# The order of operations in a software-pipelined delta-rule stage, changed on four engines

**Profiler page.** One profiled execution on the slowest core, in us unless ns is written; L12 is line 12 of the kernel. 1 busy time (PEld: TensorE's weight loads), 2 busy tenths in 40 slices (PEclk: granted clock), 3 DMA queues, 4 the chain that ended last, 5 costly groups with the idle time before them and its releaser, 6 DMA issues. The chain is left out here.

```text
span 4013.7 us, 93357 instructions
## 1 busy us (share of the span) xinstructions
PE 3861.3 (96%) x29128; PEld 2165.5 (54%) x29128; DVE 3249.9 (81%) x6996; ACT 3053.0 (76%) x9828; POOL 1037.9 (26%) x1653
## 2 busy tenths in 40 slices
PE   6999999999999999999999999997899999998999
PEld 5566666666666666666666666665723333332555
DVE  6888888888888888888888888886588888884332
ACT  3888888888888888888888888886547777777221
POOL 1333333333333333333333333333221000000121
PEclk7999999999999999999999999998979999999999
DMA  2110110111101111011110111100221101010000
GB/s 86 28 35 29 32 37 27 32 32 32 37 27 32 32 32 37 26 33 32 32 37 23 35 32 32 37 22 24 48 64 19 20 17 16 16 16 1 6 6 11
DMA packets 144223, 117.82 MB, mean 29 GB/s; under 512 B 58961, under 2 KB 120401, under 8 KB 143730
## 3 DMA queue, kind: packets, MB, share of 16 engines
q1 hardware_dynamic: 144114, 116.44, 10.9%
HBM read 74.55 MB, written 6.29 MB: 20 GB/s over the span
## 5 line engine op out<-in xcount | busy, mean ns | idle before, releaser
L1977 ACT ACTIVATE probs<-s_ps 128x512 f32<-128x512 f32 x1024 | 555.0, 598 | 221.1 <-PE s_ps L1911 191.5
L2044 DVE TENSOR_REDUCE row_max<-m_ps 128x1 f32<-128x1024 f32 x512 | 609.1, 1217 | 83.7 <-PE m_ps L1900 83.6
L1292 POOL TENSOR_TENSOR gated<-o,z_silu 128x512 f32<-128x512 f32 x128 | 162.5, 1269 | 1605.5 <-DVE o L1162 1590.8
L1055 DVE SCALAR_TENSOR_TENSOR conv<-raw,taps,conv 128x512 f32<-128x512 f32 x768 | 549.7, 743 | 0.0
L593 PE MATMUL bank<-h_res,w_qkv 128*128 (+1 forms) x1024 | 509.3, 620 | 11.0 <-DMA w_qkv<-in_L_attn_W_qkvz 8.9
L1111 DVE COPY_PREDICATED z_neg<-block_masks_sb,bank 128x512 f32<-128x512 int32 x512 | 373.3, 729 | 147.0 <-PE bank L671 136.8
L932 ACT ACTIVATE r_blk<-bank 32x128 f32<-32x128 f32 x1536 | 406.4, 265 | 13.6
L1911 PE MATMUL s_ps<-raw 75*128 75x512 bf16 x1024 | 310.3, 383 | 4.2 <-ACT probs L1977 3.5
L1900 PE MATMUL m_ps<-raw 72*128 72x512 bf16 x1024 | 285.6, 395 | 16.4 <-PEq L1401 8.0
L768 PE MATMUL bank<-w_out,o_t 128*128 (+1 forms) x1024 | 277.6, 394 | 0.8 <-ACT o_t L981 0.8
L645 PE MATMUL bank<-w_z,h_in 128*128 128x256 f32 x1024 | 278.1, 394 | 0.0
(11 more groups left out here) (289 smaller groups left out, 8479.3 us busy)
## 6 DMA issues: line engine op xcount, KB each, us to landing
h_in<-h_res SPq DMA_DIRECT2D x128, 256.0 KB
decay<-gate_sums SPq DMA_DIRECT2D x128, 256.0 KB, 3.4
raw<-qk_rows SPq DMA_DIRECT2D x288, 32.0 KB
w_qkv<-in_L_attn_W_qkvz SPq DMA_DIRECT2D x16, 512.0 KB
w_z<-in_L_attn_W_qkvz SPq DMA_DIRECT2D x16, 256.0 KB
w_out<-in_L_attn_W_out SPq DMA_DIRECT2D x16, 256.0 KB
qk_rows<-qk_parts SPq DMA_DIRECT2D x16, 192.0 KB, 2.3
raw<-qk_rows SPq DMA_DIRECT2D x144, 16.0 KB
```

What stands on the lines that cost most here:

```text
L1055: dve.scalar_tensor_tensor(conv[j][:, a], src, w, conv[j][:, a], ALU.mult, ALU.add).then_inc(dve_conv, 1)
L1977: act.activation(probs[slot % 2][:, h, :], ring(u, p, ("s", slot, h))[:], ACT.Exp, scale=float(HD) ** -0.5).then_inc(exp, 1)
L2044: dve.tensor_reduce(row_max[hq][:, t % 16:t % 16 + 1], m_ps[t % 2][:], AX.X, ALU.max).then_inc(red, 1)
```

**Starting point.**

| what | value |
|---|---|
| time, median of 3 runs | 4012.85 us (4011.04 to 4014.82) |
| the profiled execution | 4015.54 us, span 4013.7 us |
| busy in the whole span | PE 3861.3 us (96%), DVE 3249.9 (81%), ACT 3053.0 (76%), POOL 1037.9 (26%) |
| busy in 1200 to 2200 us, in the delta stage | PE 984.8 us, DVE 885.4, ACT 865.4, POOL 329.6 |
| granted TensorE clock in that stretch | 1.00 |

**Computes.**

```python
q = _l2norm(q); k = _l2norm(k)                  # q, k, v: silu of a 4-tap convolution of h @ W_qkvz
G = jnp.cumsum(gc, -1)
diff = G[..., :, None] - G[..., None, :]
M = jnp.where(strict, bc[..., :, None] * jnp.exp(diff) * (kc @ kc.T), 0.0)
A = jnp.where(incl, scale * jnp.exp(diff) * (qc @ kc.T), 0.0)
Tinv = solve_triangular(I + M, I, lower=True)
...
def step(S, xs):
    u = u0_ - w_ @ S
    o = A_ @ u + qd_ @ S
    S = jnp.exp(gC_) * S + kd_.T @ u
    return (S, o)
...
xg = o * jax.nn.silu(z)
xg = xg * jax.lax.rsqrt(jnp.mean(xg * xg, -1, keepdims=True) + 1e-06) * norm_weight
return xg.reshape(B, T, -1) @ W_out
```

**Change tried.** Every engine keeps its operations and buffers. TensorE takes turn_v right behind level_block(4), then project_b ahead of level_pair, and project_z(0) behind grow_pair; two waits are left out, as the new order on VectorE implies them. ScalarE takes gated_sums(i-2) behind distances(i), where gated_sums(i-1) ended the body, and moves decays, value_rows, grown_half and a raw_copy up. VectorE takes query_rows, conv operation 3, residues and silu_values earlier, and blocks_t(4) and silu_keys later. GpSimd computes row_differences(i+1) in body i where it computed row_differences(i), with row_differences(0) ahead of the loop.

```diff
--- before.py
+++ after.py
@@ -788,22 +788,21 @@
                     queries_state(i - 1, q)
                     need(pe, dve_t, TURNS * (i - 1) + 4)
                     level_block(4, i - 1)
+                    turn_v(i - 1, q)
                 if live(0):
                     keys_keys(i, p)
                 if live(1):
                     grow_block(4, i - 1)
+                if live(p - 2):
+                    project_b(i, p)
+                if live(1):
+                    level_pair(i - 1, q)
+                    turn_blocks(4, i - 1)
+                    keys_state(i - 1, q)
+                    grow_pair(i - 1)
                 if live(0):
                     project_z(i, p, 0)
                 if live(1):
-                    turn_blocks(4, i - 1)
-                    turn_v(i - 1, q)
-                    level_pair(i - 1, q)
-                if live(p - 2):
-                    need(pe, dve_qs, i - 1 + 1)
-                    project_b(i, p)
-                if live(1):
-                    grow_pair(i - 1)
-                    keys_state(i - 1, q)
                     turn_level_half(i - 1, q)
                 if live(0):
                     turn_blocks(0, i)
@@ -813,7 +812,6 @@
                 if live(1):
                     grow_half(i - 1)
                 if live(p - 2):
-                    need(pe, dve_rhs, i - 1 + 1)
                     project_a(i, p)
                 if live(0):
                     need(pe, act_rh, i - 1 + 1)
@@ -992,17 +990,21 @@
                 q = 1 - p
                 if live(0):
                     distances(i, p)
+                if live(2):
+                    gated_sums(i - 2)
                 if live(1):
                     grown_compact(3, i - 1)
                     grown_blocks(3, i - 1)
                 if live(0):
                     square_sums(i)
+                    decays(i, p)
+                if live(1):
+                    value_rows(i - 1, q)
+                if live(0):
                     key_rows(i, p)
-                    decays(i, p)
                 if live(1):
                     grown_compact(4, i - 1)
                     grown_blocks(4, i - 1)
-                    value_rows(i - 1, q)
                 if live(0):
                     compact_m(i, p)
                 if live(1):
@@ -1011,10 +1013,9 @@
                     expand_first(i)
                 if live(1):
                     turned_half(i - 1)
+                    grown_half(i - 1)
                 if live(0):
                     gates_tanh(i)
-                if live(1):
-                    grown_half(i - 1)
                 if live(-p):
                     conv_tanh(1 - p, 8 * i + 16)
                 if live(0):
@@ -1023,18 +1024,15 @@
                 if live(1):
                     update_rows(i - 1)
                     update_ends(i - 1, q)
+                if live(p - 2):
+                    raw_copy(pair(i, p), 2 * p + 1, pe_pb, i + 3, act_rb)
                 if live(2):
                     output_rows(i - 2)
                 if live(0):
                     grown_compact(2, i)
+                    grown_blocks(2, i)
                 if live(p - 2):
                     raw_copy(pair(i, p), 2 * p, pe_pa, i + 3, act_ra)
-                if live(0):
-                    grown_blocks(2, i)
-                if live(p - 2):
-                    raw_copy(pair(i, p), 2 * p + 1, pe_pb, i + 3, act_rb)
-                if live(1):
-                    gated_sums(i - 1)
             turns(act, body)
 
         @block.vector
@@ -1211,39 +1209,35 @@
                     blocks_t(3, i - 1)
                 conv_ops(1)
                 if live(1):
+                    query_rows(i - 1, q)
                     join_block(4, i - 1)
                 conv_ops(2)
-                if live(1):
-                    query_rows(i - 1, q)
                 if live(0):
                     key_products(i)
-                if live(1):
-                    blocks_t(4, i - 1)
+                conv_ops(3)
                 if live(0):
                     mix(i, p)
                 if live(1):
                     join_pair(i - 1)
-                conv_ops(3, 4)
+                    blocks_t(4, i - 1)
+                conv_ops(4)
                 if live(0):
                     first_level(i)
-                conv_ops(5)
                 if live(1):
+                    residues(i - 1, q)
                     copy_half(i - 1)
                 if live(0):
                     blocks_t(0, i)
-                if live(1):
-                    residues(i - 1, q)
-                conv_ops(6, 7)
+                conv_ops(5, 6, 7)
                 if live(0):
                     join_block(1, i)
                     gates_silu(i, p)
                     weights_t(i, p)
+                    silu_values(i, p)
+                    blocks_t(1, i)
+                    join_block(2, i)
                 if live(-1):
                     silu_keys(i + 1, q)
-                if live(0):
-                    blocks_t(1, i)
-                    join_block(2, i)
-                    silu_values(i, p)
                 if live(1):
                     outputs(i - 1, q)
                 if live(0):
@@ -1305,14 +1299,16 @@
                 pool.tensor_tensor(scaled[:], gated[:], o_rnorm[:].unsqueeze(2).to_broadcast([P, M, P]), ALU.mult).then_inc(pl_x, 1)
                 pool.wait_ge(pl_x, n + 1)
 
+            row_differences(0, 0)
+
             def body(i, p, live):
                 q = 1 - p
                 if live(1):
                     scales(i - 1, q)
                 if live(2):
                     gate_outputs(i - 2, p)
-                if live(0):
-                    row_differences(i, p)
+                if live(-1):
+                    row_differences(i + 1, q)
                 if live(2):
                     output_norms(i - 2)
                     scale_outputs(i - 2)
```

**Forecast.** The prediction took a loop of state update, loads, row_differences, beta_r2 and mix to bound each step: 11.0 + 13.7 = 24.7 us, 3.9 us more, so 126 steps give +490 us: 4500 us, range 4420 to 4575.

**Effect.** The edit cost 21.3% of the run time.

The changed kernel took 4870.28 us (median of 6 runs, 4864.02 to 4872.33) beside 4014.07 us for the kernel before on the same chip: 1.213 times as long, 95% interval 1.212 to 1.215. That is 856 us more, or 6.8 us in each of 126 steps. The span of the profiled execution is 4870.5 us; the large groups of the later stages agree (row_max 609.1 us busy before, 609.4 after).

The account below looks back on a forecast made before the run.

Parts of the forecast that it names:

- GpSimd can't start row_differences until the load lands, near 5.1 us after the state update: GpSimd, delta stage: the gate_in load lands at 1518.5, so row_differences can't start before; the state update ends at 1513.37.
- Everything behind it on GpSimd moves mix, to 11.0 us after the state update instead of 6.8: GpSimd to VectorE: row_differences' 1.04 us plus 4.7 us through beta_r2 make mix about 4.2 us late.
- From mix to the end of the state update 13.7 us, 0.3 less than before: VectorE stretch after mix: 14.0 us before; one conv operation leaves, one short copy enters, estimated 0.3 us less.
- The PE order would shrink the waits for short matmuls: TensorE: work placed behind short dependent matmuls shrinks z_neg waits, 1.65 us a step; two thirds saved in the opposing case.
- the case in which the loads come early: Strongest opposing case: loads early enough, PE order saves 1.1 us in 126 steps, 3875 us; faster by over 0.2% given 0.05.

**Why the direction was right and the size was not.**

The main cause of the measured outcome is the one line of GpSimd, row_differences(i+1) ahead of scales(i). Put back alone, it took the changed kernel from 4870.3 to 4097.9 us; made alone in the kernel before, it gave 4807.8 us. It costs because its inputs are loaded by SyncE behind gate_end, which waits for the state update: with gate_end issued behind those loads and every other order as changed, the kernel took 4017.6 us. Putting the same operation behind 2.7 us of GpSimd's other work, so that less of it stands behind the late load, gave 4419.2 us. These four runs name the loop: state update, loads, row_differences, scales, mix, state update.

Point by point:

- *GpSimd can't start row_differences until the load lands, near 5.1 us after the state update.* Right in an ordinary step: it started 4.9 to 5.3 us after.
- *Everything behind it on GpSimd moves mix, to 11.0 us after the state update instead of 6.8.* Right in kind, and 0.9 us too small in the mean. With 2.7 us of work taken out from between, it was 8.3 us in a step of that run, so this work does count. Over eight steps of the changed kernel (mix at 1282.60 to mix at 1504.85 us) the mean is 11.9. Five of them have 11.1 to 11.6: from the start of row_differences to mix GpSimd takes 6.0 to 6.3 us there, where the forecast had 5.7. The other three have 13.1, 12.1 and 12.6 us. In them SyncE also issues, ahead of the loads for row_differences, weights or convolution taps of the next head, and row_differences starts 7.5, 6.0 and 7.0 us after the state update. The forecast had left out these loads, which come once in eight steps. Each of the two is worth about 0.4 us a step, together some 110 us in all.
- *From mix to the end of the state update 13.7 us, 0.3 less than before.* This is the step that failed. It measured 15.9 us in the mean of the same eight steps. The effect of the order itself was read almost right: with row_differences put back this stretch takes 13.9 us, where the kernel before has 14.2 (the forecast took a step of the kernel before as 20.8 us, it is 20.9, so it had 14.0). The missing 2.0 us are TensorE's clock, which the sum left out. The trace of the changed kernel shows it, window by window, with the busy times of PE, PEld, DVE, ACT and POOL, then the granted clock, DMA share and GB/s:

```profile
1500.00:1502.50 2.50, 1.70 (x22) 0.92 (x21) 0.10 (x1) 0.08 (x1) 2.21 (x3) 1.00 0.00 0
1502.50:1506.50 4.00, 0.00 (x0) 0.00 (x0) 1.65 (x7) 0.47 (x2) 1.97 (x6) 0.68 0.00 0
1506.50:1509.50 3.00, 2.77 (x15) 1.59 (x18) 2.39 (x8) 2.52 (x9) 0.00 (x0) 0.50 0.00 0
1509.50:1512.00 2.50, 2.50 (x34) 1.74 (x34) 1.82 (x4) 0.28 (x1) 0.00 (x0) 0.74 0.00 0
1512.00:1516.00 4.00, 4.00 (x33) 2.44 (x31) 3.38 (x7) 3.30 (x10) 0.00 (x0) 1.00 0.00 0
```

  TensorE does nothing for 5.0 us while it waits for what follows mix (1501.70 to 1506.73), the granted clock falls to 0.50, which is 1.2 of 2.4 GHz, and the first work after the wait runs at it: the matmuls of project_z(0) take 2.08 us, in each of the eight steps, instead of 1.13. Those matmuls stand on the path from mix to the state update, and so do the short ones around them: the matmuls of grow_half start 7.0 us after mix in this step, and 5.2 us after it with row_differences put back. The 1.8 us between them are still there at the state update, so they go round the loop.

  The Trainium skill gives the two levels in "TensorE: Matmul & The Clock Gate", "Part 1: The HAM clock gate": an idle array drops to 1.2 GHz and a busy one gets 2.4 back. The trace agrees, with 0.50 behind the wait and 1.00 again from 1512 us on.

  A run of the changed kernel that gave TensorE 8 matmuls a step in this wait, with their result thrown away, took 176 us less, 1.4 us a step. Where it kept the clock, in eight of twelve steps, the stretch took 13.9 us; in the other four it took 15.4 to 15.5. So the clock costs at least these 1.5 us. That it is the whole 2.0 rests on the trace alone.
- *The PE order would shrink the waits for short matmuls.* TensorE's wait for z_neg shrank from 1.65 to 0.89 us a step, but under a loop set elsewhere this is worth nothing. And where the loop was opened, with the loads ahead of gate_end, nothing was won either: 4017.6 us against 4013.5. Its waits for z_neg were 83.8 us in 1000 where the kernel before had 79.1. The 3875 us that the forecast gave for the case in which the loads come early was therefore too low.

The sum again, with what the trace of the changed kernel shows: 11.9 + 15.9 = 27.8 us a step instead of 24.7. The kernel before had 20.9, so the step grew by 6.8 us where the forecast had 3.9. Of the 2.9 us between them 2.0 are the stretch behind mix, that is the clock, and 0.9 the one ahead of it. The forecast of 4500 us, with 4575 as its upper end, was 370 us too low.

With the new orders on the other three engines and row_differences in its old place the kernel lost 84 us. The trace of that run shows ScalarE's distances(i) waiting 0.9 us a step for row_differences(i), ahead of its other work, and the stretch from the state update to mix is 0.9 us longer than before. With the look-ahead and early loads, where this wait is absent, 80 of the 84 us were gone. So in the changed kernel the look-ahead does away with this one wait, and its loads bring a much larger one.

Why the orders win nothing even with both waits gone stays open. The traces show where it is lost: from mix to the end of the state update the run with early loads takes 13.93 us instead of 14.20, and from there to mix 7.03 instead of 6.75. No run separates the causes of the second.

**What to carry to other kernels.**

Before an operation is moved a step ahead, look for the load that feeds it and for what that load stands behind in its issuing engine's order: a list of loads that is issued in order and has one transfer that waits for the end of a step ties all transfers behind it to that end. An operation that now waits for such a load also holds back what follows it on its own engine, here seven operations of 4.7 us, the last of which a long chain needs. When a forecast says that TensorE will wait several microseconds a step, price the matmuls behind the wait at the lower clock as well, if they stand on the path: here the same matmuls took 2.08 us instead of 1.13.

**What the runs showed of the hardware that was not expected.**

Adding work to the changed kernel made it faster: with 8 matmuls of 128x256 a step whose result is thrown away the time fell from 4870.3 to 4693.8 us, and the granted clock over the span rose from 0.889 to 0.968. With 16 it was 4841.8 us at a clock of 0.983, as the extra work then ended later than the wait: VectorE waited 1.2 us for the matmuls behind it.

Even with the 8, TensorE's clock was not kept in every step. The lower clock came in four of twelve steps, behind 1.8 to 3.0 us without a matmul, while another step kept the full clock behind 3.1 us. So the length of the last gap alone doesn't tell which step is slow.

A small operation on GpSimd took three times as long in some steps: the addition to o_rnorm of 128x4 took 0.20 us in the kernel before and 0.64 us in ordinary steps of the changed kernel, where it started while VectorE ran a convolution. It took 0.20 us in the three steps with the heads' loads too. VectorE was busy with another operation at its start in the kernel before as well, and no run isolated the cause.

The wait sits with the issuer of a load: in both kernels the issue of gate_end comes 0.1 us after the state update ends (1513.37 and 1513.49 before, 1520.59 and 1520.72 after), and h_in, decay and gate_in are issued after it, within 2.1 us. "DMA: Bandwidth & Descriptors" of the Trainium skill, in "Anatomy of one DMA — SWDGE (gpsimd) path", says that the DMA engines themselves don't wait on semaphores and that the wait happens on the issuing sequencer; the trace agrees, for loads that SyncE issues.
